# State sums of a selective scan added in half chunks, with pair sums on GpSimd and D u on ScalarE

## The chip, the cores and the metric

The kernel runs on one core of one Trainium2 chip. The metric is the device time of one execution in microseconds (us), as the median of several runs. A profile is of one further execution; its times are us unless marked ns.

## The reference, cut to what matters

The input is 4 images of 192 channels by 64 x 64 pixels. Layer 0 is a Mamba block (a selective scan over 4096 tokens, 384 inner channels, 16 states), layer 1 an attention over the 4096 pixels with 4 heads. The part that the change touches is the scan:

```python
def step(hc, inp):
    d_t, B_t, C_t, u_t_ = inp
    dA = jnp.exp(d_t[..., None] * A)
    hc = dA * hc + (d_t * u_t_)[..., None] * B_t[:, None, :]
    y_t = jnp.einsum('bdn,bn->bd', hc, C_t)
    return (hc, y_t)
...
_, ys = jax.lax.scan(step, h0, xs_scan)
y = ys.transpose(1, 0, 2) + u_c * Dskip
```

So `y` is the product D u plus a sum over 16 states, and that sum is what is reorganised.

## The kernel before

The program goes through the four images one after the other. For each it runs a projection (`layer0_project`), the scan (`scan_and_attend`), the rest of layer 0 and the projection of layer 1. The attention of an image runs beside the scan of the next one: the first scan is alone, the second to fourth have 13 of the 16 attention units of the image before beside them, and after the last image an attention of 16 units runs alone. A unit is one head and 1024 pixels and has 32 steps, so that a scan with attention has 13 x 32 = 416 steps.

A scan takes 4 chunks of 1024 tokens, in each the 16 states, in each state 2 halves of 512 tokens, in each half 3 blocks of 128 channels. One (chunk, state, half, block) is a piece, q in the code; there are 4 x 16 x 6 = 384 in a scan, and 64 (chunk, state) pairs, a in the code. A piece passes through four engines:

- ScalarE, `decay(q)`, line 786: exp(delta A) from `delta` into a bank of `h` in PSUM; there are 3 banks, and a bank is free again when `hc_ready` and `carried` have come.
- GpSimd, `inflow(q)`, line 825: `dbu` = delta u times B, with 4 buffers (`DBUS`), so that GpSimd can be at most 4 pieces ahead of VectorE's scan.
- VectorE, `recur(q)`, line 869: the scan along the tokens; `keep_last(q)`, line 876: its last column; `outflow(q - 1)`, line 883: `hc` = h times C. `hc` has 2 buffers (`HCS`) of one whole state, [128, 3, 1024].
- GpSimd, `add_state(a)`, line 834: once all 6 pieces of a state are in `hc`, a DMA that adds the 1536 KB to `y` in SBUF. GpSimd issues it after a wait for the landing of the adding DMA before it (`added`), since both add to the same bytes of `y`. VectorE waits for that landing before it writes the `hc` buffer again (line 882).

GpSimd's order in a state is: three `inflow`, the adding DMA of the state before, three `inflow`. At the start of a scan, and after the states 12, 13 and 14 of each chunk for the next one, it also runs `start_block`: `y` = D u (line 811, [128, 1024]) and then `du` = delta u (line 814). ScalarE's order is a fixed interleave: after the first 3 pieces, the `decay` of the pieces are spread evenly over the attention steps, each of which has one exponential of [128, 1024] (line 647) between TensorE's scores (line 614) and TensorE's weighing (line 628). At the start of a scan with attention ScalarE first issues the loads of the attention's first two units (line 579), and only then the first `decay`. SyncE loads B and C of each state (line 728, broadcast to 128 partitions, 3 buffers), loads `delta` and `u` of the next chunk at state 4 (lines 719 and 720), and stores the `y` of the chunk before at state 5 (line 733).

## Time and profile before

| | us |
|---|---|
| median of 3 runs | 7839.63 (7825.22 to 7841.16) |
| profiled execution, its own time | 7840.84 |
| its span | 7839.1 |
| busy: PE, DVE, ACT, POOL | 5760.8, 5275.5, 4167.2, 2468.8 |

The four scans stand at about 236 to 1061, 1817 to 2691, 3537 to 4411 and 5259 to 6133 us of the span. In the page's picture in 40 slices they are the stretches in which POOL is busy 6 to 7 tenths and the DMA share is 9. PE is at 0 in the first of them and at 9 in the other three. The page puts POOL at 31% of the span, but that is a mean over stages in which it does nothing. The windows of each scan are therefore read by themselves, then the waits in them, then the order of instructions.

### The profile page before, as it was taken

The page shows a single profiled execution, that of the slowest core. Times are in us where ns is not written, and L with a number is a line of the kernel's source. Part 1 is how long each engine was busy: PE and PEld are TensorE (multiplying, and loading weights), DVE is VectorE, ACT ScalarE, POOL GpSimd, SP SyncE. Part 2 cuts the span into 40 slices and gives each one's busy share as a digit, 9 for nine tenths or more (in the row PEclk, how much of TensorE's full clock was granted, in tenths as well). Part 3 has the DMA queues.
Part 4 walks back from the last instruction along what each step waited for, and adds up shares of the span by engine and source line. Part 5 has one row for each costly group of instructions (what it writes and reads, how often), then busy time and mean ns, then how long its engine had stood idle before and what let it go on. Part 6 is the DMA issues. An engine that isn't in the chain of part 4 may idle for free. (4 is left out here: it accounts for less than half of the span.)

```text
span 7839.1 us, 66268 instructions
## 1 busy us (share of the span) xinstructions
PE 5760.8 (73%) x20508; PEld 1817.3 (23%) x20508; DVE 5275.5 (67%) x6448; ACT 4167.2 (53%) x4660; POOL 2468.8 (31%) x1952
## 2 busy tenths in 40 slices
PE   7000005477999779579999779669999778899998
PEld 3000002331222124222222124222222224222222
DVE  6788878966788778668878777668888788200001
ACT  4333311146888625248888524258888434366663
POOL 0677720005677400006667300017666200000000
PEclk8555557678999888779999888779999888899999
DMA  2899961228999921438999812449999613300002
GB/s 101 213 226 225 214 179 27 65 105 215 225 224 217 213 76 42 126 130 207 227 225 219 210 32 62 117 154 215 227 231 220 164 38 77 76 18 18 10 18 71
DMA packets 343057, 1108.77 MB, mean 141 GB/s; under 512 B 120108, under 2 KB 122616, under 8 KB 324312
## 3 DMA queue, kind: packets, MB, share of 16 engines
q1 hardware_dynamic: 248176, 650.03, 27.7%
q0 software_dynamic: 69632, 402.67, 26.6%
q10 hardware_dynamic: 24872, 51.61, 2.0%
q8 instruction: 167, 2.74, 0.1%
q14 instruction: 210, 1.72, 0.1%
HBM read 522.23 MB, written 179.31 MB: 89 GB/s over the span
## 5 line engine op out<-in xcount | busy, mean ns | idle before, releaser
L647 ACT ACTIVATE mix_p<-mix_ps_s,keep_temp 128x1024 f32<-128x1024 f32 x1760 | 2107.7, 1199 | 589.6 <-PE mix_ps_s L614 587.8
L869 DVE TENSOR_TENSOR_SCAN mix_ps_h<-mix_ps_h,mix_carry,mix_dbu 128x512 f32<-128x512 f32 x1536 | 1973.7, 1285 | 395.5 <-ACT mix_ps_h L786 191.2
L614 PE MATMUL mix_ps_s<-mix_q,mix_k 96*128 96x512 f16 x7040 | 1848.2, 386 | 252.2 <-DMA mix_v<-scratch_v 164.3
L825 POOL TENSOR_TENSOR mix_dbu<-mix_du,mix_bc 128x512 f32<-128x512 f32 x1536 | 2006.2, 1658 | 46.1 <-DMA mix_bc<-scratch_bc 33.2
L628 PE MATMUL mix_ps_o<-mix_p,mix_v 128*64 128x512 f32 x7040 | 1913.3, 622 | 11.1 <-ACT mix_o L671 10.9
L786 ACT ACTIVATE mix_ps_h<-mix_delta,keep_a 128x512 f32<-128x512 f32 x1536 | 1055.5, 687 | 797.4 <-DVE mix_hc L883 712.4
L883 DVE TENSOR_TENSOR mix_hc<-mix_ps_h,mix_bc 128x512 f32<-128x512 f32 x1536 | 1035.8, 674 | 255.4 <-DMA mix_y<-mix_hc 254.7
L614 PEld LDWEIGHTS mix_ps_s<-mix_q,mix_k 96*128 96x128 f16 x7040 | 549.2, 98 | 2124.0 <-issue 1252.3
L983 PE MATMUL l0post_ps_ps<-l0post_acc,keep_w_out 128*96 128x512 f32 x384 | 194.3, 645 | 1099.7 <-DVE l0post_acc L1032 1099.7
L1381 DVE SCALAR_TENSOR_TENSOR l1pre_qkv<-l1pre_pad,keep_dw,l1pre_qkv 96x2048 f32<-96x2048 f32 x384 | 880.6, 2339 | 3.7
L667 DVE COPY mix_o<-mix_ps_o 113x512 f32<-113x512 f32 x16 | 11.1, 691 | 1037.4 <-PE mix_ps_o L628 1037.4
L600 POOL MEMSET mix_v<- 128x960 f32 x4 | 3.6, 899 | 2108.2 <-POOLq L55 2108.2
L834 POOL DMA_DIRECT2D mix_y<-mix_hc x256 | 308.1, 1204 | 1018.6 <-DMA mix_y<-mix_hc 868.3
L628 PEld LDWEIGHTS mix_ps_o<-mix_p,mix_v 128*64 128x64 f32 x7040 | 351.0, 135 | 767.1 <-issue 690.1
L1032 DVE SCALAR_TENSOR_TENSOR l0post_acc<-l0post_pad,keep_le,l0post_acc 128x1024 f32<-128x1024 f32 (+1 forms) x448 | 476.6, 1122 | 2.3
L341 PE MATMUL l0pre_ps_ps<-l0pre_x,l0pre_in_proj 96*128 96x512 f32 x768 | 399.9, 686 | 65.6 <-ACT l0pre_z_silu L399 37.0
L1211 PE MATMUL l1pre_ps_ps<-between_x,l1pre_w_qkv 96*96 96x512 f32 x768 | 369.6, 633 | 25.1 <-DVE between_x L1360 25.1
L983 PEld LDWEIGHTS l0post_ps_ps<-l0post_acc,keep_w_out 128*96 128x96 f32 x384 | 66.0, 176 | 1218.1 <-issue 1058.5
L647 ACT ACTIVATE l1pre_p<-l1pre_ps_s,keep_temp 128x1024 f32<-128x1024 f32 x192 | 230.7, 1203 | 119.5 <-PE l1pre_ps_s L614 115.4
L998 ACT ACTIVATE between_x<-l0post_ps_ps 96x512 f32<-96x512 f32 x64 | 37.9, 592 | 455.9 <-PE l0post_ps_ps L986 455.9
L1284 ACT ACTIVATE l1pre_pad<-l1pre_ps_ps,keep_dw 96x512 f32<-96x512 f32 x192 | 131.5, 685 | 276.7 <-PE l1pre_ps_ps L1211 276.7
L1225 PE MATMUL l1pre_ps_ss<-keep_head_sum,l1pre_sq 96*128 96x2 f32 x1024 | 203.5, 336 | 67.8 <-ACT l1pre_sq L1305 67.8
(161 smaller groups left out, 4276.3 us busy)
## 6 DMA issues: line engine op xcount, KB each, us to landing
mix_y<-mix_hc POOLq DMA_DIRECT2D x256, 1536.0 KB, 11.9
mix_bc<-scratch_bc SPq DMA_DIRECT2D x512, 512.0 KB, 5.3
scratch_u<-l0pre_u_conv SPq DMA_DIRECT2D x12, 2048.0 KB, 6.3
scratch_z<-l0pre_z_silu ACTq DMA_DIRECT2D x12, 2048.0 KB, 6.7
mix_delta<-scratch_delta SPq DMA_DIRECT2D x48, 512.0 KB, 13.6
mix_du<-scratch_u SPq DMA_DIRECT2D x48, 512.0 KB, 15.9
scratch_y<-mix_y SPq DMA_DIRECT2D x16, 1536.0 KB, 18.1
l0post_y_in<-scratch_y SPq DMA_DIRECT2D x24, 1024.0 KB, 7.4
```

The source lines that it names most:

```text
L341: mm = pe.matmul(ps[:, t % 4, :], w_in[:, k, m * 128:(m + 1) * 128], x[:, k, c * BANK:(c + 1) * BANK], start=(k == 0), stop=(k == NCB - 1))
L614: mm = pe.matmul(self.s_ps[:, g % self.s_bufs, cols], self.k[:, kv, t * 128:(t + 1) * 128], self.q[:, qb, part, cols], start=(part == 0), ...
L628: mm = pe.matmul(self.o_ps[half * VROW:(half + 1) * VROW, i % self.o_bufs, :], self.v[:, kv, t, :], self.p[:, g % 3, half * BANK:(half + 1 ...
L647: act.activation(self.p[:, g % 3, :], self.s_ps[:, g % self.s_bufs, :], ACT.Exp, bias=self.keep["temp"][:, 1, h:h + 1], scale=self.keep["t ...
L786: act.activation(h[:, q % HBANKS, :], delta[:, j % 2, m, cols], ACT.Exp, scale=keep["a"][:, m, n:n + 1]).then_inc(da_ready, 1)
L825: pool.tensor_tensor(dbu[:, q % DBUS, :], du[:, j % 2, m, cols], bc[:, a % BCS, 0, cols], ALU.mult).then_inc(dbu_ready, 1)
L834: pool.dma_start(y[:, j % 2, :, :], hc[:, a % HCS, :, :], accum_op=ALU.add, max_dma_last_dim=6144).then_inc(added, 16)
L869: dve.tensor_tensor_scan(h[:, q % HBANKS, :], h[:, q % HBANKS, :], dbu[:, q % DBUS, :], carry[:, col:col + 1], ALU.mult, ALU.add).then_inc ...
L883: dve.tensor_tensor(hc[:, a % HCS, m, cols], h[:, q % HBANKS, :], bc[:, a % BCS, 1, cols], ALU.mult).then_inc(hc_ready, 1)
L1032: ins = dve.scalar_tensor_tensor(dst, src, w, dst, ALU.mult, ALU.add)
L1211: mm = pe.matmul(ps[0:CB, t % 2, :], w_qkv[:, k, j * CB:(j + 1) * CB], x[:, k, c * BANK:(c + 1) * BANK], start=(k == 0), stop=(k == NCB - 1))
L1381: ins = dve.scalar_tensor_tensor(dst, src, w, dst, ALU.mult, ALU.add)
```

## The change

The unit of the sum becomes half a chunk of one state (`u`, 128 in a scan): [128, 3, 512], 768 KB. `hc` becomes 5 such buffers, and `y` is laid out by halves. Each half of `y` has its own semaphore `added[half]`, so that the adding DMAs of the two halves can be on their way together; two on the same half still wait for each other. Of every four states the first is not added by DMA: GpSimd adds its `hc` to that of the second (a `tensor_tensor` of [128, 1536]), waits for that sum, and issues the DMA for both. So 3 of 4 states cause DMAs, two each: 96 in a scan of 768 KB in place of 64 of 1536 KB. `finish_unit` runs 8 pieces (`LAG`) behind `inflow`. VectorE waits before it writes an `hc` buffer for the landing, or for the pair sum where the buffer held a first state. D u goes from GpSimd to ScalarE (`skip`): at the start of a scan one before each of the first three `decay`, and for the next chunk ahead of the states 9, 10 and 11; GpSimd waits for it (`y_init`) before it overwrites `du`. `y` is stored by halves, and two semaphores are reset after each scan in place of one.

```diff
--- before.py
+++ after.py
@@ -684,21 +684,26 @@
         PER = DB * PIECES
         STATES = NST * NTC
         ALL = STATES * PER
-        NG, NU = att.steps, len(units)
-        BCS, HBANKS, DBUS, HCS = 3, 3, 4, 2
+        NG, NU, LAG = att.steps, len(units), 8
+        BCS, HBANKS, DBUS, HCS = 3, 3, 4, 5
+        first = lambda a: a % 4 == 0
+        second = lambda a: a % 4 == 1
+        lands = lambda a: sum(not first(i) for i in range(a + 1))
+        sums = lambda a: sum(first(i) for i in range(a + 1))
         chunk_in = [[ph.sem(f"chunk_in{i}_{m}") for m in range(DB)] for i in range(2)]
         y_stored = [ph.sem(f"y_stored{i}") for i in range(2)]
         bc_in = [ph.sem(f"bc_in{i}") for i in range(BCS)]
         du_done, y_init, da_ready = ph.sem("du_done"), ph.sem("y_init"), ph.sem("da_ready")
         dbu_ready, h_ready, hc_ready = ph.sem("dbu_ready"), ph.sem("h_ready"), ph.sem("hc_ready")
-        added, carried, cleared = keep["added"], ph.sem("carried"), ph.sem("cleared")
+        added, paired = keep["added"], ph.sem("paired")
+        carried, cleared = ph.sem("carried"), ph.sem("cleared")
         if scan:
             delta = ph.sb("delta", [128, 2, DB, TC])
             du = ph.sb("du", [128, 2, DB, TC])
-            y = ph.sb("y", [128, 2, DB, TC])
+            y = ph.sb("y", [128, 2, PIECES, DB, BANK])
             bc = ph.sb("bc", [128, BCS, 2, TC])
             dbu = ph.sb("dbu", [128, DBUS, BANK])
-            hc = ph.sb("hc", [128, HCS, DB, TC])
+            hc = ph.sb("hc", [128, HCS, DB, BANK])
             h = ph.ps("h", [128, HBANKS, BANK])
             carry = ph.sb("carry", [128, NST * DB])
 
@@ -729,8 +734,10 @@
                              ).then_inc(bc_in[a % BCS], 16)
 
         def store_y(sp, j):
-            sp.wait_ge(added, 16 * NST * (j + 1))
-            sp.dma_start(token("y", j), y[:, j % 2, :, :]).then_inc(y_stored[j % 2], 16)
+            for half in range(PIECES):
+                sp.wait_ge(added[half], 16 * lands(NST * (j + 1) - 1))
+                sp.dma_start(token("y", j)[:, :, half * BANK:(half + 1) * BANK], y[:, j % 2, half, :, :]
+                             ).then_inc(y_stored[j % 2], 16)
 
         with nc.Block(no_gpsimd_drain=True) as block:
 
@@ -765,7 +772,7 @@
                     att.store(sp, NU - 1)
                 if scan:
                     for i in range(2):
-                        sp.wait_ge(y_stored[i], 16 * len(range(i, NTC, 2)))
+                        sp.wait_ge(y_stored[i], 16 * PIECES * len(range(i, NTC, 2)))
                 att.end(sp)
 
             @block.tensor
@@ -775,11 +782,21 @@
 
             @block.scalar
             def _(act):
+                def skip(j, m):
+
+                    act.wait_ge(chunk_in[j % 2][m], 32 * (j // 2 + 1))
+                    if j >= 2:
+                        act.wait_ge(y_stored[j % 2], 16 * PIECES * (j // 2))
+                    act.activation(y[:, j % 2, :, m, :], du[:, j % 2, m, :].rearrange("p (h l) -> p h l", h=PIECES), ACT.Copy,
+                                   scale=keep["inner"][:, 2, m:m + 1]).then_inc(y_init, 1)
+
                 def decay(q):
 
-                    j, n, m, _, cols = place(q)
-                    if n == 0:
-                        act.wait_ge(chunk_in[j % 2][m], 32 * (j // 2 + 1))
+                    j, n, m, a, cols = place(q)
+                    if q < DB:
+                        skip(0, q)
+                    if q % PER == 0 and NST - 7 <= n < NST - 7 + DB and j + 1 < NTC:
+                        skip(j + 1, n - (NST - 7))
                     if q >= HBANKS:
                         act.wait_ge(hc_ready, q - HBANKS + 1)
                         act.wait_ge(carried, q - HBANKS + 1)
@@ -805,11 +822,6 @@
                 def start_block(j, m):
 
                     i = DB * j + m
-                    pool.wait_ge(chunk_in[j % 2][m], 32 * (j // 2 + 1))
-                    if j >= 2:
-                        pool.wait_ge(y_stored[j % 2], 16 * (j // 2))
-                    pool.tensor_scalar(y[:, j % 2, m, :], du[:, j % 2, m, :], keep["inner"][:, 2, m:m + 1], None,
-                                       ALU.mult).then_inc(y_init, 1)
                     pool.wait_ge(y_init, i + 1)
                     pool.tensor_tensor(du[:, j % 2, m, :], delta[:, j % 2, m, :], du[:, j % 2, m, :],
                                        ALU.mult).then_inc(du_done, 1)
@@ -825,14 +837,20 @@
                     pool.tensor_tensor(dbu[:, q % DBUS, :], du[:, j % 2, m, cols], bc[:, a % BCS, 0, cols],
                                        ALU.mult).then_inc(dbu_ready, 1)
 
-                def add_state(a):
-
-                    j = a // NST
-                    pool.wait_ge(hc_ready, PER * (a + 1))
-                    if a >= 1:
-                        pool.wait_ge(added, 16 * a)
-                    pool.dma_start(y[:, j % 2, :, :], hc[:, a % HCS, :, :], accum_op=ALU.add,
-                                   max_dma_last_dim=6144).then_inc(added, 16)
+                def finish_unit(u):
+
+                    a, half = divmod(u, PIECES)
+                    if first(a):
+                        return
+                    pool.wait_ge(hc_ready, DB * (u + 1))
+                    if second(a):
+                        pool.tensor_tensor(hc[:, u % HCS, :, :], hc[:, u % HCS, :, :], hc[:, (u - PIECES) % HCS, :, :],
+                                           ALU.add).then_inc(paired, 1)
+                        pool.wait_ge(paired, PIECES * (sums(a) - 1) + half + 1)
+                    if lands(a - 1) > 0:
+                        pool.wait_ge(added[half], 16 * lands(a - 1))
+                    pool.dma_start(y[:, a // NST % 2, half, :, :], hc[:, u % HCS, :, :], accum_op=ALU.add,
+                                   max_dma_last_dim=6144).then_inc(added[half], 16)
 
                 att.ones_beside_v(pool)
                 if not scan:
@@ -843,11 +861,12 @@
                         start_block(0, q)
                     inflow(q)
                     a, r = divmod(q, PER)
-                    if r == DBUS - 2 and a >= 1:
-                        add_state(a - 1)
+                    if q >= LAG and (q - LAG) % DB == 0:
+                        finish_unit((q - LAG) // DB)
                     if r == PER - 1 and a % NST >= NST - 1 - DB and a % NST < NST - 1 and a // NST + 1 < NTC:
                         start_block(a // NST + 1, a % NST - (NST - 1 - DB))
-                add_state(STATES - 1)
+                for u in range((ALL - 1 - LAG) // DB + 1, STATES * PIECES):
+                    finish_unit(u)
 
             @block.vector
             def _(dve):
@@ -878,9 +897,14 @@
                 def outflow(q):
                     _, _, m, a, cols = place(q)
                     dve.wait_ge(h_ready, q + 1)
-                    if a >= HCS:
-                        dve.wait_ge(added, 16 * (a - HCS + 1))
-                    dve.tensor_tensor(hc[:, a % HCS, m, cols], h[:, q % HBANKS, :], bc[:, a % BCS, 1, cols],
+                    u = q // DB
+                    if u >= HCS:
+                        old, half = divmod(u - HCS, PIECES)
+                        if first(old):
+                            dve.wait_ge(paired, PIECES * (sums(old) - 1) + half + 1)
+                        else:
+                            dve.wait_ge(added[half], 16 * lands(old))
+                    dve.tensor_tensor(hc[:, u % HCS, m, :], h[:, q % HBANKS, :], bc[:, a % BCS, 1, cols],
                                       ALU.mult).then_inc(hc_ready, 1)
 
 
@@ -893,9 +917,11 @@
                     keep_last(q)
                 outflow(ALL - 1)
 
-        nc.gpsimd.dma_reset(range(added.num, added.num + 1))
+        for sem in added:
+            nc.gpsimd.dma_reset(range(sem.num, sem.num + 1))
         nc.all_engine_barrier()
-        nc.sync.sem_clear(added)
+        for sem in added:
+            nc.sync.sem_clear(sem)
 
 
 def layer0_finish(nc, io, keep, dram, x, x_stats, b, units):
@@ -1537,7 +1563,7 @@
     }
     with ExitStack() as ctx:
         keep = {k: ctx.enter_context(nc.sbuf_tensor(f"keep_{k}", shape, F32)) for k, shape in kept.items()}
-        keep["added"] = ctx.enter_context(nc.semaphore("added"))
+        keep["added"] = [ctx.enter_context(nc.semaphore(f"added{i}")) for i in range(TC // BANK)]
         setup(nc, io, keep)
 
 
```

## Rows read from the trace of the kernel before

**Rows 1.** Windows: us, busy of PE, PEld, DVE, ACT, POOL, granted clock, DMA share, GB/s
```profile
236.00:1061.00 825.00, 0.00 (x0) 0.00 (x0) 717.25 (x1152) 264.17 (x382) 603.44 (x468) 0.50 0.91 217
1817.00:2691.00 874.00, 836.30 (x3324) 213.17 (x3326) 726.82 (x1150) 732.65 (x813) 595.93 (x464) 0.98 0.91 217
...
5259.00:6133.00 874.00, 835.95 (x3328) 212.97 (x3328) 727.19 (x1152) 733.24 (x814) 596.83 (x464) 0.98 0.91 217
7000.00:7600.00 600.00, 600.00 (x2427) 153.82 (x2428) 6.91 (x10) 364.74 (x304) 0.00 (x0) 1.00 0.07 16
```

**Rows 2.** Waits in the first scan: total us, times, longest us
```profile
POOL mix_y L834 <- DMA mix_y<-mix_hc: 206.6, 52, 9.8
DVE mix_hc L883 <- DMA mix_y<-mix_hc: 48.4, 29, 6.7
...
DVE mix_ps_h L869 <- POOL mix_dbu L825: 32.8, 6, 14.0
```

**Rows 3.** Timeline of the first scan: start us, us, engine, line, idle before
```profile
509.51 0.69 DVE L883 TENSOR_TENSOR mix_hc<-mix_ps_h,mix_bc 128x512 f32<-128x512 f32 x1 [4.25 <-DMA mix_y<-mix_hc]
509.94 1.20 POOL L834 DMA_DIRECT2D mix_y<-mix_hc  x1 [7.37 <-DMA mix_y<-mix_hc]
...
510.72 7.81 POOL L825 TENSOR_TENSOR mix_dbu<-mix_du,mix_bc 128x512 f32<-128x512 f32 x6
...
514.39 1.28 DVE L869 TENSOR_TENSOR_SCAN mix_ps_h<-mix_ps_h,mix_carry,mix_dbu 128x512 f32<-128x512 f32 x1
...
516.23 1.28 DVE L869 TENSOR_TENSOR_SCAN mix_ps_h<-mix_ps_h,mix_carry,mix_dbu 128x512 f32<-128x512 f32 x1
```

**Rows 4.** Timeline, start of the first scan
```profile
229.32 2.85 POOL L811 TENSOR_SCALAR mix_y<-mix_du,keep_inner 128x1024 f32<-128x1024 f32 x1 [228.87 <-DMA mix_du<-scratch_u]
232.25 2.34 POOL L814 TENSOR_TENSOR mix_du<-mix_delta,mix_du 128x1024 f32<-128x1024 f32 x1
...
251.05 1.28 DVE L869 TENSOR_TENSOR_SCAN mix_ps_h<-mix_ps_h,mix_carry,mix_dbu 128x512 f32<-128x512 f32 x1
```

**Rows 5.** Line 834, adding DMA (ns; landing us), and its queue (packets, MB, share)
```profile
L834 POOL DMA_DIRECT2D mix_y<-mix_hc x256: 1173/1202/1357, 258.8 to 6134.9; - x128
...
DMA to landing us min/median/max: 10.7/11.9/17.9
...
q0 software_dynamic: 69632, 402.67, 26.6%
```

**Rows 6.** Timeline of TensorE alone, and of ScalarE beside a scan
```profile
7200.99 1.04 PE L614 MATMUL mix_ps_s<-mix_q,mix_k 96*128 96x512 f16 x4
...
7202.97 1.04 PE L614 MATMUL mix_ps_s<-mix_q,mix_k 96*128 96x512 f16 x4
...
2201.15 1.20 ACT L647 ACTIVATE mix_p<-mix_ps_s,keep_temp 128x1024 f32<-128x1024 f32 x1 [0.19 <-PE mix_ps_s L614]
```

**Rows 7.** Waits in the second scan
```profile
PE mix_ps_s L614 <- ACT mix_p L647: 29.4, 20, 8.2
```

**Rows 8.** Timeline, start and end of the second scan
```profile
1791.41 25.67 ACTq L579 DMA_DIRECT2D mix_q<-scratch_q  x4
...
1818.40 1.91 ACT L786 ACTIVATE mix_ps_h<-mix_delta,keep_a 128x512 f32<-128x512 f32 x3
...
1819.10 4.86 PE L614 MATMUL mix_ps_s<-mix_q,mix_k 96*128 96x512 f16 x12 [45.23 <-DMA mix_v<-scratch_v]
...
1823.19 1.19 ACT L647 ACTIVATE mix_p<-mix_ps_s,keep_temp 128x1024 f32<-128x1024 f32 x1
...
2689.38 2.79 PE L628 MATMUL mix_ps_o<-mix_p,mix_v 128*64 128x512 f32 x12
```

**Rows 9.** Timeline, end of the first scan
```profile
1060.26 0.68 DVE L883 TENSOR_TENSOR mix_hc<-mix_ps_h,mix_bc 128x512 f32<-128x512 f32 x1
1063.51 1.21 POOL L834 DMA_DIRECT2D mix_y<-mix_hc  x1 [6.45 <-DMA mix_y<-mix_hc]
...
1081.88 0.20 POOL L968 MEMSET l0post_pad<- 128x132 f32 x1 [17.16 <-POOLq L55]
```

## The prediction

> **What bounds the kernel now.** I read the windows of each scan first, then the waits in the first and second scan, then the timelines. The first scan, alone, takes 825 us in which VectorE is busy 717, GpSimd 603 and the DMA engines 91% of the time; no engine is full [rows 1]. The waits tell why: GpSimd waits 206.6 us at the adding DMA for the landing of the one before, in 52 of 64 cases, and VectorE 48.4 us for an `hc` buffer that the same landing frees [rows 2]. The timeline shows one such stop: VectorE idle 4.25 us and GpSimd 7.37 us, then the next DMA is issued. Undisturbed, VectorE starts a piece every 1.84 us (514.39 to 516.23) [rows 3]. An adding DMA lands 11.9 us (median) after its issue [rows 5], so the chain of landings allows a state about every 12 us, where VectorE alone would need 6 x 1.84 = 11.04 us.
>
> The scans with attention take 874 us with TensorE busy 836 [rows 1]. One attention step takes TensorE 1.98 us when nothing else runs (7200.99 to 7202.97) [rows 6], so 416 steps are a floor of 824 us. In the second scan TensorE runs from 1819.1 to 2692.2, 873 us [rows 8]: 49 us are lost. 29.4 us of them are its waits for exponentials, in 20 pieces up to 8.2 us [rows 7]; the rest goes with the lower granted clock, 0.98 over the window against 1.00 in the attention alone [rows 1]. ScalarE's fixed order ties attention to scan: a `decay` that waits for `hc_ready` holds the next exponential. So here the scan can give back at most the 49 us.
>
> **The first scan.** The work of 384 pieces on VectorE is 384 x 1.84 = 707 us. GpSimd, by 4 states (24 pieces; one is a first, one a second, two are plain):
> - Products: 6 in 7.81 us with the last one's tail, from the end of the issue at 511.14 to 518.53, thus 1.23 each [rows 3]; 24 are 29.6 us, as before.
> - Pair sums: a product of 512 columns costs 1.23 and one of 1024 columns 2.34 [rows 3, 4], so 1.11 more for 512 columns and 1.23 + 2 x 1.11 = 3.45 us for 1536. With the wait for its own end (0.08, the gap between 229.32 + 2.85 and 232.25 [rows 4]) 3.5 us, twice: 7.0 us. No row shows 1536 columns; three products of 512 bound it from above at 3.7, and 1.5 times the 2.34 from below at 3.5 less the fixed part; I take the line through the two.
> - DMA issues: 6 in place of 4. The engine's time at one is 1.20 us [rows 3, 5]. Half the bytes may need less (no row; at best 0.6), and an issue with another DMA still on its way may need more: every issue of before came after the last landing, so no row shows it. I take 1.2: 7.2 us.
> - D u is gone (2.85 x 3 a chunk), delta u stays: 3 x 2.34 = 7.0 us a chunk.
> Sum 29.6 + 7.0 + 7.2 = 43.8 us beside VectorE's 44.2, and 45.6 with delta u spread over the chunk. GpSimd is thus as full as VectorE. What counts is how it is spread: a second state costs it 7.4 + 7.0 + 2.4 = 16.8 us, 5.8 more than VectorE's 11.04; its lead of 4 pieces is 7.4 us, and the plain (9.8) and first (7.4) states give 6.1 back. So groups without delta u run at VectorE's pace; state 13, a second with 2.34 more, and the two after it overdraw the lead by some 2.6 us a chunk, 10 us a scan.
>
> The DMA side: an add of 1536 KB takes each of the 16 engines 26.6% x 7839 / 256 = 8.15 us [rows 5], 64 of them 522 us of the 0.91 x 825 = 751 busy, and the rest, 229, is 3.6 us a state. New: 6.1 + 3.6 = 9.7 of 11.04 us on average, but 8.15 + 3.6 = 11.7 in a state that lands, made good in the first states. A half costs 4.07 us of the engines; from the shortest landing, 10.7, I estimate 10.7 - 4.07 = 6.6 us alone and 8 to 9 with its neighbour on the way. On one half, GpSimd comes to the next issue after 1.2 + 3.7 + 1.2 + 3.7 = 9.8 us at the earliest, so waits are rare and short. The loads of the next chunk and the store of `y` (4.5 MB, 21 us at 217 GB/s [rows 1]) delay them once a chunk; 5 `hc` buffers give VectorE 5 halves = 27 us between writes of one. I put 14 us a scan on it. Bounds for all stops: 0 and, if landings stay at 11.9, what the second rival gives.
>
> Today's loss is 825 - 707 = 118 us. After, the start leaves 4 (next part), GpSimd's lead 10, landings 14, in all 28. Gain 90, of which the start has 8.
>
> **Starts and ends.** First scan: before, GpSimd does 2.85 + 2.34 + 1.23 before each of the first three scans; the fourth is at 251.05 [rows 4]. After, ScalarE does D u in 1.2 us (a [128, 1024] activation [rows 6]) and GpSimd 2.34 + 1.26: first scan at 229.3 + 1.2 + 3.6 = 234.3, the third 2 x 4.3 later (with the load of block 1), the fourth near 244.9: 6 us earlier (in the 8 above).
>
> With attention it turns round. ScalarE is held until 1817 by issuing the attention's loads (25.67 us for four) [rows 8], while GpSimd does D u and delta u unseen; at 1818.4 ScalarE starts its `decay` and the scan follows. After, GpSimd must wait for ScalarE's D u: 1818.4 + 1.2 + 3.6 = 1823.3 for the first scan, 1827.0 and 1830.7 for the next two. The second exponential stands behind `decay(3)`, which waits for the first `outflow`: 1829.6 in place of 1823.19 [rows 8], and the fourth is 8 us late. TensorE has about 1.7 us of slack, so each of the three scans loses 7 us. The other 9 D u of a scan come at 0.19 us idle a step [rows 6] and 1.7 us slack: cover, unless `y`'s store is late; it is due at state 5, the first reader at 9.
>
> Ends: the last state lands 13.3 us after VectorE's last product (1060.9, issue 1063.5, landing near 1074.4), and the store runs until 1081.88 [rows 9]. After, one half is already away and the last lands some 8 to 12 us after, with a half store: 5 us gain in each of 4 scans.
>
> **Scans with attention.** Pace 4 x 6 x 2.16 = 51.8 us per 4 states for GpSimd's 45.6 and 39 of DMA: the load falls to 88% and 75%, so the stops that now cost 49 us should go but for some 14, with the clock's share of them. With the start's 7 the gain is 49 - 14 - 7 = 28, and with the end 33 each.
>
> **Sum.** 90 + 5 + 3 x 33 = 194 against the profiled 7840.8 (the median, 7839.6, is 1 us off, within the runs' spread of 16). I round the unknown waits against the gain by 20: 7665.
>
> The Trainium skill, "DMA: Bandwidth & Descriptors", section "Anatomy of one DMA", gives a GpSimd-issued DMA as 2.0 us plus bytes/436e3: 5.6 us for 1536 KB, where this trace has 11.9. By it two halves need 7.6 us a state even one after the other, landings would never hold GpSimd, and the estimate would move to the third rival's. The same page, section "Issuing engines are not separate DMA queues", says that transfers in flight together share the 16 engines. By it a second DMA on its way buys only their idle time (9% in these rows), and the second rival is what it would do here.
>
> **Rivals.** (1) *An issue is dearer with a DMA in flight.* Place: the DMA issue on GpSimd (line 834 before). Per 4 states GpSimd needs 38.4 + 6x; it is slower than now where this passes 4 x 12.9 in the first scan (x = 2.2) and 4 x 13.6 in the others (x = 2.7). At x = 3: 16 x 56.4 = 902 in each, +77 and 3 x 29: about 8000. Against: max 1.36 of 256 issues [rows 5], though all alone. 0.06.
> (2) *Landings of halves stay near 11.9*, as the engines are at 91% already. Plain states then wait 2.1 us twice per 4 states and half: 45.6 + 4.2 = 49.8, the first scan 797 (28 less), the others below 51.8 but with less cover: 20 each, ends 0: 28 + 60 = 88, so 7750. 0.17.
> (3) *Everything follows VectorE and TensorE*: first scan 715, the others 832, ends 5 each: 110 + 3 x 40 + 20 = 250, so 7590 to 7610. 0.15.
> (4) *TensorE's loss is not the scan's* (unit changes, clock), so the others gain nothing but their ends and pay 7 each: 90 + 5 - 21 + 15 = 89, so 7750. For it: 20 us of the 49 are no recorded wait. 0.1.
> (5) D u's move with no other effect, the sum as long as before: within 0.2%. 0.03.
> Forecast: 0.49.
>
> **Range.** Forecast 7630 to 7700; with (2), (3) and (4): 7600 to 7765. A measurement can tell 0.2% (16 us). Faster 0.91, same 0.03, slower 0.06.
>
> **What would show it.** Right: in the first scan GpSimd's landing waits fall from 207 us below 50, VectorE's window is near 740, the new pair sum is 3.4 to 3.5 us; the others' windows are near 840 and the first scans in them start 4 us after ScalarE. Wrong: issues above 2 us (rival 1), half landings near 12 (2), TensorE's waits for exponentials still near 29 us a scan (4), or VectorE idle before line 869 for products all through the scan, which would mean a dearer pair sum.

## The result and the profile after

| | us |
|---|---|
| kernel after, median of 4 runs | 7720.93 (7715.17 to 7731.05) |
| kernel before, beside it | 7835.12 (7825.22 to 7841.16) |
| ratio | 0.9857, 95% interval 0.9840 to 0.9874 |
| profiled execution of after: span | 7719.4 (before 7839.1) |

The change made the kernel 1.4% faster, 114 us between the medians and 119.7 us between the spans. The forecast of the likeliest case was 7665 (7630 to 7700), so the direction and the wide range held and the size did not: 175 us were forecast.

The page's engine row and picture of after. GpSimd is busy 36% of the span (31% before), and in the picture POOL stands mostly at 8 tenths in the scans where it was at 6 or 7, and the DMA share falls from 9 to 7 or 8:

```profile
PE 5756.6 (75%) x20508; PEld 1816.8 (24%) x20508; DVE 5286.0 (68%) x6448; ACT 4209.4 (55%) x4708; POOL 2814.0 (36%) x2160
...
POOL 0688920006788500008788300028788100000000
...
DMA  2678751226887812446888713447788513200002
```

The windows of the first and the second scan of after (same columns as [rows 1]):

```profile
234.00:1023.00 789.00, 0.00 (x0) 0.00 (x0) 710.27 (x1152) 276.62 (x394) 691.24 (x522) 0.50 0.78 196
1773.00:2630.00 857.00, 834.57 (x3328) 212.97 (x3328) 733.46 (x1152) 741.86 (x826) 700.73 (x524) 0.98 0.78 192
```

The first scan is 789 us, not the 740 that the prediction looked for, the second 857, not 840. VectorE's busy time in the first scan is nearly the same as before (710 and 717 us), GpSimd's went from 603 to 691 and the DMA engines' share from 0.91 to 0.78: the work moved from the DMA engines to GpSimd. By stages, up to the first instruction of the part behind a scan (from the start of the span for the first, from the scan's own first instruction for the others), the gain is 43.7 us in the first and 24.5, 27.4 and 24.1 in the others, which is the whole 119.7.

The waits in the first scan of after, to be held against [rows 2]:

```profile
DVE mix_ps_h L888 <- issue: 49.3, 16, 8.3
DVE mix_ps_h L888 <- POOL mix_dbu L837: 36.7, 9, 12.8
POOL mix_dbu L837 <- DMA mix_bc<-scratch_bc: 32.2, 7, 9.8
...
POOL mix_y L852 <- DMA mix_y<-mix_hc: 18.5, 13, 3.7
```

The wait that bounded the kernel is gone: GpSimd waits 18.5 us for landings (206.6 before), VectorE never for an `hc` buffer (48.4 before). VectorE now waits for products alone, 86.0 us (the first two rows; "issue" stands here where the product came only just before). Before, it waited 70.2 us for products (32.8 of them in [rows 2], 37.4 more under "issue") and 48.4 for buffers, 118.6 in all, so not all of the 86.0 is new. By the timeline the 86.0 us are 18.0 before the first three pieces of the scan, 23.0 before the first piece of state 5 in three chunks, and 45.0 behind the pair sums. The prices, from the instructions that touch `hc`:

```profile
L852 POOL DMA_DIRECT2D mix_y<-mix_hc x384: 852/878/1512, 264.2 to 6017.6; - x192
L847 POOL TENSOR_TENSOR mix_hc<-mix_hc x128: 3419/3458/3966, 260.4 to 5997.8; 128x1536 f32<-128x1536 f32 x128
...
DMA to landing us min/median/max: 5.7/9.8/13.3
```

A pair sum is 3.46 us in the median (3.45 estimated), an issue 0.88 (1.20 taken), a landing of a half 5.7 at the least and 9.8 in the median (6.6, and 8 to 9).

The last two are new. GpSimd at the pair sums of a second state of the first scan, and VectorE's stop behind them:

```profile
457.81 3.42 POOL L847 TENSOR_TENSOR mix_hc<-mix_hc 128x1536 f32<-128x1536 f32 x1
...
462.14 4.00 POOL L837 TENSOR_TENSOR mix_dbu<-mix_du,mix_bc 128x512 f32<-128x512 f32 x3
465.81 3.70 POOL L847 TENSOR_TENSOR mix_hc<-mix_hc 128x1536 f32<-128x1536 f32 x1
...
470.41 4.00 POOL L837 TENSOR_TENSOR mix_dbu<-mix_du,mix_bc 128x512 f32<-128x512 f32 x3
```

```profile
472.07 1.29 DVE L888 TENSOR_TENSOR_SCAN mix_ps_h<-mix_ps_h,mix_carry,mix_dbu 128x512 f32<-128x512 f32 x1 [2.09 <-issue]
```

From 457.81 to 470.41 GpSimd makes two pair sums (3.72 us each with the wait for its own end), issues a half behind each and finishes only three products. The next product begins at 470.41, and VectorE, at 472.07, has stood 2.09 us for it. The other stop is the load of B and C. SyncE's queue in the second chunk of the first scan, and GpSimd's product that waits for it:

```profile
461.57 0.43 SPq L724 DMA_DIRECT2D mix_delta<-scratch_delta  x1
...
473.97 0.82 SPq L733 DMA_DIRECT2D mix_bc<-scratch_bc  x2
474.84 3.82 SPq L739 DMA_DIRECT2D scratch_y<-mix_y  x2
485.02 20.19 SPq L733 DMA_DIRECT2D mix_bc<-scratch_bc  x4
...
501.18 7.37 POOL L837 TENSOR_TENSOR mix_dbu<-mix_du,mix_bc 128x512 f32<-128x512 f32 x6 [9.75 <-DMA mix_bc<-scratch_bc]
```

The six loads of the next chunk (3 MB, from 461.57) and the store of `y` stand ahead of B and C, whose issue at 485.02 takes 20.19 us for four, and GpSimd waits 9.75 us until 501.18. VectorE's stop behind it is 8.3 us.

### The profile page after: what moved, and what is told of

It reads as the page before. It is cut to its first block and busy times, and to the rows that moved or that the text cites. A ratio compares the mean times of both kernels' runs of the same rounds, so it can differ in the third digit from the quotient of the medians.

```text
span 7719.4 us, 66667 instructions
## 1 busy us (share of the span) xinstructions
PE 5756.6 (75%) x20508; PEld 1816.8 (24%) x20508; DVE 5286.0 (68%) x6448; ACT 4209.4 (55%) x4708; POOL 2814.0 (36%) x2160
## 5 line engine op out<-in xcount | busy, mean ns | idle before, releaser
L837 POOL TENSOR_TENSOR mix_dbu<-mix_du,mix_bc 128x512 f32<-128x512 f32 x1536 | 2072.9, 1561 | 406.4 <-DVE mix_ps_h L888 312.7
L847 POOL TENSOR_TENSOR mix_hc<-mix_hc 128x1536 f32<-128x1536 f32 x128 | 458.4, 3581 | 0.0
L852 POOL DMA_DIRECT2D mix_y<-mix_hc x384 | 394.4, 1027 | 155.5 <-DMA mix_y<-mix_hc 72.6
```

The lines of the kernel that those rows point to most:

```text
L837: pool.tensor_tensor(dbu[:, q % DBUS, :], du[:, j % 2, m, cols], bc[:, a % BCS, 0, cols], ALU.mult).then_inc(dbu_ready, 1)
L847: pool.tensor_tensor(hc[:, u % HCS, :, :], hc[:, u % HCS, :, :], hc[:, (u - PIECES) % HCS, :, :], ALU.add).then_inc(paired, 1)
L852: pool.dma_start(y[:, a // NST % 2, half, :, :], hc[:, u % HCS, :, :], accum_op=ALU.add, max_dma_last_dim=6144).then_inc(added[half], 16)
```

## The experiments

Theory A was: with the landing waits gone, GpSimd's lead (pair sums in bursts) and loads whose lead is counted in states set the pace, and the start of the scans with attention lost 7 to 8 us to D u. The rivals B stand in each text. "First" and "second" below are the stretches from VectorE's first scan instruction to its last in the first and the second scan: 822.3 and 870.1 in the kernel before, 785.5 and 849.1 in the kernel after. The medians of before in the three sets were 7837.1, 7836.2 and 7836.0.

| run | median us | ratio to before (95%) | first | second |
|---|---|---|---|---|
| after | 7720.9 | 0.9857 (0.9840 to 0.9874) | 785.5 | 849.1 |
| e1_lead | 7650.9 | 0.9767 (0.9751 to 0.9783) | 749.1 | 837.7 |
| e2_spread | 7674.9 | 0.9800 (0.9784 to 0.9816) | 763.6 | 839.7 |
| e3_nopair | 7706.0 | 0.9836 (0.9819 to 0.9852) | 739.2 | 863.2 |
| e4_serial | 8121.6 | 1.0365 (1.0348 to 1.0382) | 910.2 | 927.2 |
| e5_du_gpsimd | 7796.5 | 0.9947 (0.9930 to 0.9963) | 815.9 | 863.6 |
| e6_du_first | 7696.8 | 0.9816 (0.9800 to 0.9833) | 787.3 | 845.4 |
| e7_swap | 7710.5 | 0.9840 (0.9824 to 0.9857) | 785.5 | 846.0 |
| e8_all | 7601.1 | 0.9697 (0.9681 to 0.9713) | 724.4 | 827.3 |
| e9_all_nopair | 7573.4 | 0.9674 (0.9658 to 0.9690) | 721.3 | 827.8 |
| e10_pair_beside | 7589.6 | 0.9686 (0.9670 to 0.9702) | 730.1 | 825.8 |
| e11_du_alone | 7817.1 | 0.9980 (0.9970 to 0.9989) | 800.5 | 869.1 |
| e12_dbus_only | 7677.8 | 0.9799 (0.9782 to 0.9815) | 767.3 | 841.6 |

### A longer lead for GpSimd

```diff
-        NG, NU, LAG = att.steps, len(units), 8
-        BCS, HBANKS, DBUS, HCS = 3, 3, 4, 5
+        NG, NU, LAG = att.steps, len(units), 11
+        BCS, HBANKS, DBUS, HCS = 3, 3, 6, 5
```

> The changed kernel with 6 buffers for the products in place of 4 and finish_unit 11 pieces behind in place of 8, so that GpSimd may be further ahead when the two pair sums of a second state come. Theory A (the lead of 4 pieces does not cover the peak of 2 pair sums, 2 issues and 4 products, 14.1 us, so VectorE stops 2.1 us at each second state and 5 us at the last one of a chunk): the first scan's window falls from 788 us by 30 to 45 us, its stops at line 888 of 2.1 us are gone, the scans with attention gain 0 to 4 us each; in all 7720 to about 7675. Rival B (what holds VectorE are the landings of the adding DMAs and the loads of B and C): no change, 7710 to 7725, the first scan at 780 to 790.

Measured: 70 us faster than after, more than A's 45; the first scan 36 us shorter, and the others 11, 14 and 16 rather than 0 to 4. Its waits in the first scan:

```profile
POOL mix_dbu L837 <- DMA mix_bc<-scratch_bc: 27.2, 4, 9.1
DVE mix_ps_h L888 <- POOL mix_dbu L837: 26.2, 5, 12.3
...
DVE mix_ps_h L888 <- issue: 16.0, 4, 6.1
```

VectorE's waits for products fell from 86.0 to 42.2 us, while GpSimd still waits 27.2 us for B and C. The stops of 2.1 us are gone; one of 1.7 to 2.2 is left at state 15 of the first three chunks. A holds for the first scan. In the second scan VectorE's waits for products fell from 60.6 to 40.2 us, so GpSimd's bursts held the scans with attention too, which the prediction had ruled out by a mean load of 88% and A had put at 0 to 4 us.

### Product buffers alone

```diff
-        BCS, HBANKS, DBUS, HCS = 3, 3, 4, 5
+        BCS, HBANKS, DBUS, HCS = 3, 3, 6, 5
```

> The changed kernel with 6 buffers for the products but finish_unit still 8 pieces behind. Theory A (with 8 pieces GpSimd, when further ahead, waits at finish_unit for the products with C of that half, so the lead is capped at about 5 pieces; both numbers belong together): part of the 70 us, 7680 to 7705, with GpSimd's wait for line 907 above 40 us in the first scan. Rival B (the buffers alone give the lead): 7645 to 7660.

Measured: 43 of the 70 us, just outside A's range on the good side and far from B's, so the buffers alone do not give all of it. A's reason is not shown: its sign, GpSimd's wait for line 907 in the first scan, is 11.4 us and not above 40. What the 3 pieces of `LAG` bring stays open.

### Loads spread over states

```diff
-                        if a % NST == 4 and a // NST + 1 < NTC:
-                            for m in range(DB):
-                                load_chunk(sp, a // NST + 1, m)
-                        if a % NST == BCS + 2 and a >= NST:
-                            store_y(sp, a // NST - 1)
+                        if a % NST in (3, 5, 7) and a // NST + 1 < NTC:
+                            load_chunk(sp, a // NST + 1, (a % NST - 3) // 2)
+                        if a % NST in (4, 6) and a >= NST:
+                            store_y(sp, a // NST - 1, (a % NST - 4) // 2)
```

> The changed kernel with the loads of the next chunk spread over the states 3, 5 and 7 (one block of 1 MB each) and the store of y over the states 4 and 6 (a half each), in place of 3 MB at state 4 and 1.5 MB at state 5. Theory A (the B and C of state 5 or 6 stand in the same queue behind 3 MB and come 7 to 8 us late once a chunk, as states have become shorter): GpSimd's wait for B and C in the first scan falls from 32 us to below 8, its window from 788 by 20 us, the scans with attention gain 3 to 8 us each; in all about 7685. Rival B (the loads are late because the DMA engines as a whole are too busy in that stretch): waits only move, 7710 to 7725.

Measured: 46 us faster than after, 22 in the first scan. Waits in its first scan:

```profile
DVE mix_ps_h L887 <- issue: 32.7, 13, 5.0
...
POOL mix_dbu L836 <- DMA mix_bc<-scratch_bc: 2.3, 2, 1.8
```

GpSimd's wait for B and C fell from 32.2 to 2.3 us with the same bytes moved, and VectorE's waits for products by 22 us, so the waits did not merely move, as B had it. The edit takes bytes out of the queue ahead of B and C and also spreads them in time; the two are not separated. But the DMA engines are as full for a stretch here (share 1.04 from 475 to 500 us) as in the change (1.04 from 485 to 505), and here B and C are not late.

### No pair sums

```diff
-        first = lambda a: a % 4 == 0
-        second = lambda a: a % 4 == 1
+        first = lambda a: False
+        second = lambda a: False
```

> The changed kernel without the pair sums: every state is added by DMA, in two halves on their way together (128 in a scan); the result is the same sum. Theory A (the bytes of the adding DMAs bound the scan, 8.15 + 3.6 = 11.7 us of the engines a state against 11.04 of VectorE): the first scan is at 800 to 825 us, the landing waits of GpSimd come back above 60 us, the scans with attention 855 to 870; in all 7760 to 7810. Rival B (the pair sums cost on GpSimd what they give the DMA engines): the first scan at 745 to 785, in all at or below 7720.

Measured: B for the first scan, which is 46 us shorter than with pair sums, and for the whole, 15 us faster than the change. The others are 14, 10 and 12 us longer, as A had them (855 to 870). Its windows:

```profile
234.00:976.00 742.00, 0.00 (x0) 0.00 (x0) 708.13 (x1152) 276.45 (x394) 614.32 (x521) 0.50 1.00 243
1726.00:2596.00 870.00, 834.82 (x3328) 212.96 (x3328) 736.81 (x1152) 740.89 (x825) 621.50 (x523) 0.98 0.90 218
```

The DMA share is 1.00 and the rate 243 GB/s, where the kernel before stood at 0.91 and 217 [rows 1]. My account had the engines nearly full at 0.91; here they moved 12% more in a second. The second scan's longer time goes with late loads: TensorE waited 72.7 us for v there (44.6 of it the first load), after 56.8 in the change.

### One adding DMA at a time

```diff
-                        pool.wait_ge(added[half], 16 * lands(a - 1))
+                        pool.wait_ge(added[0], 16 * lands(a if half else a - 1))
+                        pool.wait_ge(added[1], 16 * lands(a - 1))
+                    elif half:
+                        pool.wait_ge(added[0], 16 * lands(a))
```

> The changed kernel with the pair sums, but each adding DMA waits for the landing of the one before, whichever half it adds to, so that one is on its way at a time. Theory A (two on their way together are worth something: a half alone lands after 6.6 to 7.5 us, so a state that lands needs 14 to 15 us with the issues, and 4 states 44 to 49): the first scan is at 800 to 840 us, the others at 855 to 875; in all 7760 to 7820. Rival B (only the bytes matter): the first scan stays near 788, in all within 10 us of 7720.

Measured: 401 us slower than the change and 285 slower than before, far beyond A's 7760 to 7820; B is out by more still. GpSimd in two states that land, beside the loads of the next chunk:

```profile
500.75 0.88 POOL L855 DMA_DIRECT2D mix_y<-mix_hc  x1 [5.41 <-issue]
501.35 3.99 POOL L837 TENSOR_TENSOR mix_dbu<-mix_du,mix_bc 128x512 f32<-128x512 f32 x3
509.94 0.88 POOL L855 DMA_DIRECT2D mix_y<-mix_hc  x1 [4.59 <-DMA mix_y<-mix_hc]
510.55 4.00 POOL L837 TENSOR_TENSOR mix_dbu<-mix_du,mix_bc 128x512 f32<-128x512 f32 x3
519.98 0.88 POOL L855 DMA_DIRECT2D mix_y<-mix_hc  x1 [5.43 <-issue]
```

The issues come 9.2 and 10.0 us apart here. In a quiet group of four states (first issue at 604.66 us) they are 10.1, 6.3, 7.5, 6.3 and 8.6 us apart, with a landing of 6.6 (median), so a state that lands takes 14 to 16 us, near A's 14 to 15. But four states take 56.9 us (910.2 / 16) and not 44 to 49: A had counted only the three that land. From the last issue of one group to the first of the next GpSimd makes nine products and a pair sum with no landing to wait for, 16.0 us (588.64 to 604.66), and it cannot do these while it stands before a landing, since it runs its instructions in order. So the halves pay because the wait for one of them is mostly over before GpSimd comes to it (18.5 us of landing waits in the first scan of the change).

### D u back on GpSimd, everywhere

```diff
+                    if on_pool(j):
+                        pool.wait_ge(chunk_in[j % 2][m], 32 * (j // 2 + 1))
+                        if j >= 2:
+                            pool.wait_ge(y_stored[j % 2], 16 * PIECES * (j // 2))
+                        pool.tensor_scalar(y[:, j % 2, :, m, :], du[:, j % 2, m, :].rearrange("p (h l) -> p h l", h=PIECES),
+                                           keep["inner"][:, 2, m:m + 1], None, ALU.mult).then_inc(y_init, 1)
```

with `on_pool = lambda j: True`, and `skip` left out where it holds.

> The changed kernel with D u back on GpSimd everywhere (line 811's product ahead of each delta u), all else as in the change. Theory A (D u costs GpSimd 2.85 us at a place where it is the later one in the scan alone, but its move delays the start of the attention's exponentials by 7.7 us in the other three): the first scan goes from 788 to 800 to 820 us (6 at its start, up to 2.85 for each of 9 later ones), the others' TensorE starts its second step 5 to 8 us earlier and they change by -8 to +4 each; in all 7715 to 7750. Rival B (the move to ScalarE was for nothing but harm): at or below 7705.

Measured: 76 us slower than the change. The first scan lost 30 (expected), the second 14.5 (expected -8 to +4). Its windows:

```profile
235.00:1054.00 819.00, 0.00 (x0) 0.00 (x0) 710.32 (x1152) 264.46 (x383) 722.47 (x532) 0.50 0.76 189
1805.00:2673.00 868.00, 835.14 (x3328) 213.23 (x3328) 735.39 (x1152) 731.20 (x813) 715.73 (x527) 0.98 0.77 190
```

GpSimd is busy 722 of 819 us in the first scan, and VectorE's waits for products there rise from 86.0 to 116.2 us. The 2.85 us of a D u stand beside delta u in the very states where the lead is overdrawn, and what that costs in the scans with attention is more than the start that it saves. A's range is missed as well as B's.

### D u on ScalarE, alone on the kernel before

The same `skip` as in the change, on the kernel before; line 811 left out.

> The kernel before with one part of the change alone: D u on ScalarE. Theory A (D u on GpSimd costs time only where GpSimd has no slack; before, it idled 223 of 840 us in the first scan, waiting for landings): the first scan gains 6 us at its start and up to 8 at the chunk ends, each of the others loses 5 to 8 at its start and gains up to 6; in all 7825 to 7855 against about 7837. Rival B (the 75 us that it brings in the changed kernel are a property of D u's place, not of GpSimd's load): 7750 to 7790.

Measured: 19 us faster than before (0.9970 to 0.9989), a little better than A's range: the first scan gained 22 us (2 before its fourth piece, 10 in the last three states of the chunks, the rest spread), the others 0 to 6 by the same measure; of that their starts, which it does not count, take back 2 to 3. GpSimd's landing wait in the first scan of this kernel is as in [rows 2]:

```profile
POOL mix_y L839 <- DMA mix_y<-mix_hc: 208.7, 58, 9.0
```

So the move of D u is worth 19 us where GpSimd has slack and 76 where pair sums have used it up.

### D u of the first chunk on GpSimd beside attention

The edit that puts D u back on GpSimd, with `on_pool = lambda j: NU > 0 and j == 0`.

> The changed kernel, but in the three scans with attention D u of the first chunk is on GpSimd, which has nothing to do while ScalarE issues the attention's loads; the other chunks, and the first scan, have it on ScalarE. Theory A (the start of these scans lost 7.7 us to the move): the second exponential comes 4 to 5 us after TensorE's first matmul in place of 10, each of the three scans gains 5 to 8 us, the first scan is unchanged at 788; in all 7697 to 7707. Rival B (what is lost at the start is made up by the pace behind it, since VectorE needs 1.84 us a piece and TensorE 1.98): within 5 us of 7720.

ScalarE at the start of the second scan, first of after (line 790 is D u, 647 the exponentials), then of this kernel (806 is `decay`):

```profile
1772.42 1.15 ACT L790 ACTIVATE mix_y<-mix_du,keep_inner 128x1024 f32<-128x1024 f32 x1 [38.93 <-issue]
...
1778.81 1.19 ACT L647 ACTIVATE mix_p<-mix_ps_s,keep_temp 128x1024 f32<-128x1024 f32 x1
...
1783.63 1.19 ACT L647 ACTIVATE mix_p<-mix_ps_s,keep_temp 128x1024 f32<-128x1024 f32 x1
...
1789.12 1.19 ACT L647 ACTIVATE mix_p<-mix_ps_s,keep_temp 128x1024 f32<-128x1024 f32 x1
```

```profile
1769.99 1.91 ACT L806 ACTIVATE mix_ps_h<-mix_delta,keep_a 128x512 f32<-128x512 f32 x3
1772.30 1.21 ACT L647 ACTIVATE mix_p<-mix_ps_s,keep_temp 128x1024 f32<-128x1024 f32 x1 [0.40 <-PE mix_ps_s L614]
...
1774.78 1.19 ACT L647 ACTIVATE mix_p<-mix_ps_s,keep_temp 128x1024 f32<-128x1024 f32 x1
...
1778.46 1.19 ACT L647 ACTIVATE mix_p<-mix_ps_s,keep_temp 128x1024 f32<-128x1024 f32 x1
```

TensorE started at 1773.58 and 1770.38. The fourth exponential comes 15.5 us behind that in after and 8.1 here, as 7.8 in the kernel before (1826.87, behind 1819.10): 7.5 us. In all it is 24 us faster than the change by the medians, 8 a scan, at A's upper end (10 us by the two profiled executions, of which this one was its slowest run).

### The attention's loads two states earlier

```diff
-        swap_at = [min(STATES * (2 * i + 1) // (2 * NU) + BCS, STATES - 1) for i in range(NU)]
+        swap_at = [min(STATES * (2 * i + 1) // (2 * NU) + BCS - 2, STATES - 1) for i in range(NU)]
```

> The changed kernel with the attention's loads and stores of a unit two states earlier in the queue of SyncE, thus further ahead of the unit and away from the loads of the next chunk. Theory A (TensorE's wait of 12.4 us for v in the second scan is a load whose lead is counted in states, which became shorter): that wait falls below 3 us and each scan with attention gains 8 to 14 us; the first scan is unchanged; in all 7680 to 7700. Rival B (the engines of the DMA are full there, and the wait goes to the B and C loads): within 8 us of 7720, with GpSimd's wait for B and C above 25 us in the second scan.

Waits in the second scan, of after, then of this kernel:

```profile
PE mix_ps_s L614 <- DMA mix_v<-scratch_v: 56.8, 2, 44.4
DVE mix_ps_h L888 <- POOL mix_dbu L837: 49.5, 6, 35.4
...
POOL mix_dbu L837 <- DMA mix_bc<-scratch_bc: 20.6, 4, 9.2
```

```profile
POOL mix_dbu L837 <- DMA mix_bc<-scratch_bc: 46.6, 6, 10.4
...
PE mix_ps_s L614 <- DMA mix_v<-scratch_v: 44.4, 1, 44.4
```

TensorE's second wait for v (56.8 - 44.4 = 12.4 us) is gone, but GpSimd's for B and C went from 20.6 to 46.6. The gain is 10 us in all, nearly B (within 8, with this wait above 25): moving one load in the queue hits another.

### All mends together, with, without and with some pair sums

The edits of the longer lead, the spread loads, the first chunk's D u and the earlier attention loads, and delta u of the next chunk after the states 11, 12 and 15:

```diff
-                    if r == PER - 1 and a % NST >= NST - 1 - DB and a % NST < NST - 1 and a // NST + 1 < NTC:
-                        start_block(a // NST + 1, a % NST - (NST - 1 - DB))
+                    if r == PER - 1 and a % NST in (11, 12, 15) and a // NST + 1 < NTC:
+                        start_block(a // NST + 1, (11, 12, 15).index(a % NST))
```

> All together: 6 product buffers and 11 pieces behind, chunk loads and y stores spread, attention loads two states earlier, D u of the first chunk on GpSimd in the scans with attention, and delta u of the next chunk after the states 11, 12 and 15 in place of 12, 13 and 14. If the causes are separate (lead 70 us and spreading 46 us as measured against 7721, the start 18, the attention's loads 25, delta u's place 10), the sum is 7721 - 169 = 7552, the first scan at 715 to 725 and the others at 830; if they overlap, since each stop hides others, 7570 to 7620. Rival: the earlier loads collide and it is no better than 7650 of the longer lead alone.

Without `first` and `second`:

> The kernel of all four mends without any pair sum (every state added by DMA in two halves, same result). Theory A (with the attention beside it the DMA engines are full without the pair sums, 0.99 against 0.8, so that loads come late; in the scan alone the pair sums cost GpSimd more than they give): the first scan at 712 to 720 us in place of 724, each of the others at 838 to 855 in place of 828; in all 7625 to 7680. Rival B (the pair sums are of no use anywhere once GpSimd has its lead): at or below 7600.

With them only where `NU > 0`:

> The kernel of all four mends with pair sums only in the three scans with attention, none in the first. Theory A: the first scan at 712 to 720 as above, the others at 828; 7590 to 7600. Rival B (with a longer lead the pair sums cost the first scan nothing): within 4 us of 7601.

Measured: 7601, 7573 and 7590. Windows of the first, with pair sums, then of the second, without:

```profile
237.00:964.00 727.00, 0.00 (x0) 0.00 (x0) 709.40 (x1152) 276.54 (x394) 688.63 (x521) 0.50 0.84 212
1722.00:2552.00 830.00, 825.99 (x3325) 211.93 (x3327) 735.65 (x1151) 737.23 (x822) 690.04 (x518) 0.99 0.80 198
```

```profile
234.00:950.00 716.00, 0.00 (x0) 0.00 (x0) 700.23 (x1140) 275.15 (x392) 609.58 (x520) 0.50 1.01 250
1710.00:2540.00 830.00, 822.82 (x3319) 210.60 (x3317) 731.51 (x1146) 733.27 (x817) 606.64 (x515) 1.00 0.96 230
```

The stops overlap, as the second branch of the first text had it. Without pair sums the median is 28 us lower than with all of them and 16 lower than with those beside attention. The intervals of the ratios overlap (0.9681 to 0.9713, 0.9658 to 0.9690, 0.9670 to 0.9702), and the first scan, the same code in the last two, is 721.3 in one and 730.1 in the other, so a true gain of 16 is not shown; but the loss of 10 to 27 us beside attention that A expected is not there. The fuller DMA engines (0.96 in place of 0.80 in the second scan) still delay B and C: GpSimd waits 52.4 us for them there, after 30.7 with pair sums. But with the longer lead this does not reach TensorE, and the scan is as long (827.8 and 827.3). B holds: the pair sums bring nothing once the loads are spread and the lead is longer. For the third kernel A had the first scan at 712 to 720 us; it is 730.1, 6 longer than with pair sums, and the whole lies between the other two, so this run decides nothing. Where the 28 lie, by the two profiles (spans 7600.9 and 7562.7, 38.2 apart): 19.5 in the scans with their ends (9.8, 1.8, 0 and 7.9), 6.6 of it at the end of the first, where GpSimd, waiting for landings, issues the last half 6.4 us after VectorE's last product begins, and without pair sums 1.0. The other 18.7 lie before and between the scans, in code that is the same in both, and I have no cause for them. The version without pair sums, 7573.4 us or 3.3% below the kernel before, is the fastest tried.

## Why the prediction was right or wrong

7721 lies in the wide range and in no branch of it. The likeliest case ended at 7700, and the range reached to 7765 only for the second and the fourth rival, neither of which happened (below). That the range held is in part luck: of the forecast's terms the start and the ends came out, the stops did not.

**The bound of before, right.** The chain of landings held the first scan: with the halves on their way together GpSimd's landing waits fell from 206.6 to 18.5 us, and with them one at a time the same kernel takes 8122 us.

**DMA engines nearly full, wrong.** The prediction took the bytes of the adding DMAs as scarce ("the engines are at 91% already") and the pair sums as worth their price. Without pair sums the engines gave 243 to 250 GB/s. The 0.91 was the share that one chain of adding DMAs left, not their limit. The pair sums, costed right at 3.45 us, took from the scarcer engine to give to the less scarce. Halves one at a time moved 169 GB/s in the first scan at a share of 0.67, and 196 at 0.78 with two on their way (the serial run and the change, otherwise alike).

**GpSimd's sum, right; its lead, wrong.** The sum is 42.3 us by the measured prices (29.6 + 2 x 3.72 + 6 x 0.88), 43.8 forecast. The lead is the step that failed. The prediction set 5.8 us of excess over a whole second state against a lead of 7.4 and had "groups without delta u run at VectorE's pace", some 10 us a scan; measured are 45. The peak is inside the state: from the first pair sum to the product after the second, 2 x 3.72 + 2 x 0.88 + 4 x 1.23 = 14.1 us pass while VectorE uses 4 products in 7.4, thus 6.8 behind, and the lead left when the pair sum starts is shorter than 4 pieces, since GpSimd may start a product only when the scan 4 pieces back has ended. VectorE stopped 2.1 to 2.7 us behind the pair sums without delta u, before the first pieces of the states 3, 7, 11 and, in the last chunk, 15 (272 to 1011 us of the timeline), and 5 us behind those with delta u, before state 15 of the first three chunks. The longer lead gave back 36 us of the first scan.

**Landings 14 us, wrong in kind.** No `hc` buffer was late. The chunk's loads did cost, but as late B and C: 32.2 us of GpSimd's wait, 22 us of the first scan by the spread loads. The prediction had looked at what the burst does to the adding DMAs, not at what stands behind it in SyncE's queue. In the kernel before, GpSimd never waited for B and C in the first scan, and 10.9 us in the second (20.6 in the change).

**Start of the first scan and ends, right.** VectorE's fourth piece starts at 244.91 (244.9 forecast). The end of the first scan, from VectorE's last product to the part behind:

```profile
1021.74 0.68 DVE L907 TENSOR_TENSOR mix_hc<-mix_ps_h,mix_bc 128x512 f32<-128x512 f32 x1
1023.85 0.85 POOL L852 DMA_DIRECT2D mix_y<-mix_hc  x1 [3.73 <-DMA mix_y<-mix_hc]
...
1038.16 0.21 POOL L994 MEMSET l0post_pad<- 128x132 f32 x1 [13.46 <-POOLq L55]
```

15.7 us after VectorE's end at 1022.42, where [rows 9] give 20.9: 5.2 gained (5 forecast).

**Scans with attention.** Forecast 28 + 5 each, measured 24 to 27. TensorE's span in the second scan is 855.9 us (873.1 before), 32 above the 824 instead of 21. Its waits for exponentials, 29.4 us before [rows 7], are down to 6.9:

```profile
PE mix_ps_s L614 <- ACT mix_p L647: 6.9, 4, 2.9
```

Of the rest of the 32, 12.4 us are the late load of v, again a load whose lead is counted in states, and 11 stand in TensorE's own busy time (835 us for 824, at a granted clock of 0.98). The start cost 7.5 as forecast (7 to 8), and the end gave 6.8. The bursts of GpSimd had a share in the miss, as the run with the longer lead shows.

**The rivals.** Issues dearer with a DMA in flight: the longest is 1.51 us, the median fell. Landings near 11.9: 9.8. The fourth, that TensorE's loss is not the scan's: the kernel with all mends has TensorE busy 826 of 830 us at a granted clock of 0.99, so nearly all of it was. The Trainium skill's "DMA: Bandwidth & Descriptors", section "Issuing engines are not separate DMA queues", says that starting DMAs on several engines at once saves only the time of starting them. All adding DMAs here are issued by GpSimd, so no run tests that sentence; two on their way did save more than issue time (169 to 196 GB/s, above). By the sum in its section "Anatomy of one DMA" 768 KB would take an estimated 3.8 us, where an adding DMA here took 5.7 at the least.

The 20 us that the prediction took off for unknown waits were in the right direction and too few: forecast by parts 194, measured 119.7.

## What to carry to other kernels

When a wait is removed, write down the lead of every load and every engine in pieces of work and recompute it at the new, shorter piece time; here three of them (products, B and C, v) became the next stops. Set a burst against a lead at its worst point, not over its period. A DMA share of 0.9 under a chain of one transfer at a time is no proof that the engines set the pace: try two on their way before paying another engine to save bytes.

## What the runs showed of the hardware

- GpSimd's time at the issue of an adding DMA went from 1.20 us (1536 KB) [rows 5] to 0.88 (768 KB) in the median, the longest with others on their way being 1.51.
- An adding DMA of 768 KB landed 6.6 us after its issue in the median with one on its way at a time (the serial run), and 9.8 in the change, where another was mostly on its way; 1536 KB alone took 11.9 [rows 5].
- An issue can hold its engine: 25.77 us for four at ScalarE in after, 25.67 before [rows 8], and in the second scan of after one load of `delta` at 2026.93 held SyncE 21.17 us.
- The 16 engines moved 217 GB/s at a share of 0.91 by the profile [rows 1], 243 at 1.00 and 250 at 1.01 in first scans without pair sums. The share can read above 1.
